# Reordering the DMA issue of a gated delta-rule layer, and its setup

### What does this kernel compute?

```python
mixed = silu(causal_depthwise_conv4(x @ W_qkv.T))       # 2048 channels
q, k, v = split(mixed)                                  # 8 key heads, 16 value heads, 64 wide
z = x @ W_z.T; beta = sigmoid(x @ W_b.T)
g = -exp(A_log) * softplus(x @ W_a.T + dt_bias)
for each token:                                         # state S: 64 x 64 per head
    S = S * exp(g)
    S = S + k (outer) ((v - S.T k) * beta)
    o = S.T q
hn = rms_norm(o * silu(z)) * norm_weight
x1 = layernorm(x + hn @ W_out.T)
# feed-forward with ternary weights (scale: mean |w|) and 8-bit activations
h  = silu(bitlinear(x1, w_gate)) * bitlinear(x1, w_up)  # 4096 wide
out = layernorm(x1 + bitlinear(h, w_down))
```

### Which lines change?

SyncE loads the first block of x and the third block of W_qkv unchanged into the weight buffers, and ScalarE and VectorE cast them. GpSimd builds its masks before it issues its loads, in another order. In each slot SyncE issues the transposes of hn before the third weight load and the load of the residual x. The first gate projection (z of tile 0) moves from slot -2 to slot -1.

```diff
+    def z_tiles(t):
+        return [0, 1] if t == -1 else [t + 2] if 0 <= t < NTT - 2 else []
...
     def sync_setup(e):
+        for i in range(2):
+            e.dma_start(out=wblk[i][:], in_=xT_d[0, :, i * 1024:(i + 1) * 1024]).then_inc(s_first[i], 16)
+        for i in range(2):
+            e.dma_start(out=wblk[2 + i][:], in_=wqkv_d[2, :, i * 1024:(i + 1) * 1024]).then_inc(s_first[2 + i], 16)
         e.dma_start(out=dtb_rep[:], in_=dtb_d.partition_broadcast(128).squeeze(1)).then_inc(s_ld0, 16)
...
         sync_w(e, t, 0)
+        sync_codes(e, t, 0)
         p = t - 2
...
         sync_w(e, t, 1)
-        sync_codes(e, t, 0)
-        if has_tile(t):
-            if t >= 2:
-                e.wait_ge(s_x1s[t % 2], 16 * (t // 2))
-            e.dma_start(out=x1t[:, (t % 2) * 1024:(t % 2 + 1) * 1024],
-                        in_=x_d[t * 128:(t + 1) * 128, :]).then_inc(s_xr[t % 2], 16)
-        sync_w(e, t, 2)
         p = t - 1
         if has_tile(p):
             e.wait_ge(s_hn, p + 1)
...
                 e.dma_start(out=hnfm[:, ic * 128:(ic + 1) * 128], in_=hn[:, ic * 128:(ic + 1) * 128],
                             transpose=True).then_inc(s_hnf, 16)
+        sync_w(e, t, 2)
+        if has_tile(t):
+            if t >= 2:
+                e.wait_ge(s_x1s[t % 2], 16 * (t // 2))
+            e.dma_start(out=x1t[:, (t % 2) * 1024:(t % 2 + 1) * 1024],
+                        in_=x_d[t * 128:(t + 1) * 128, :]).then_inc(s_xr[t % 2], 16)
         sync_codes(e, t, 1)
...
     def pool_setup(e):
...
         e.drain().then_inc(s_gc, 1)
-        pool_xload(e, 0)
-        for m in (2, 3, 4, 5):
-            pool_wqkv(e, m)
-        pool_xload(e, 1)
-        for m in (6, 7):
-            pool_wqkv(e, m)
-        e.dma_start(out=wbaT[:], in_=wba_d).then_inc(s_wba, 16)
-        e.dma_start(out=wzT[:, 0:4096], in_=wz_d[0]).then_inc(s_wz[0], 16)
-        for m in (0, 1):
-            pool_wqkv(e, m)
-        e.dma_start(out=wzT[:, 4096:8192], in_=wz_d[1]).then_inc(s_wz[1], 16)
-        for c in range(2):
-            e.dma_start(out=woutT[:, c * 4096:(c + 1) * 4096], in_=wout_d[c]).then_inc(s_wo[c], 16)
         e.memset(Umat, 1.0)
...
         e.drain().then_inc(s_gc, 1)
+        for m in (3, 4, 5, 6, 7, 0, 1):
+            pool_wqkv(e, m)
+            if m == 5:
+                e.dma_start(out=wbaT[:], in_=wba_d).then_inc(s_wba, 16)
+        pool_xload(e, 1)
+        for c in range(2):
+            e.dma_start(out=wzT[:, c * 4096:(c + 1) * 4096], in_=wz_d[c]).then_inc(s_wz[c], 16)
+        for c in range(2):
+            e.dma_start(out=woutT[:, c * 4096:(c + 1) * 4096], in_=wout_d[c]).then_inc(s_wo[c], 16)
...
     def v_setup(e):
...
+        for i in range(2):
+            e.wait_ge(s_first[2 + i], 16)
+            e.tensor_copy(out=wqkvT[:, 4096 + i * 1024:4096 + (i + 1) * 1024], in_=wblk[2 + i][:]).then_inc(s_wc, 1)
         e.wait_ge(s_cw, 16)
...
     def s_setup(e):
+        for i in range(2):
+            e.wait_ge(s_first[i], 16)
+            e.activation(out=xfm[:, i * 1024:(i + 1) * 1024], in_=wblk[i][:], func=AF.Identity).then_inc(s_xc, 1)
         e.wait_ge(s_ld0, 64)
```

More of the change, by code:

```diff
@@ L71, in build_nc @@
     s_ge = [sem("bank0_emptied"), sem("bank1_emptied")]
+    s_first = [sem("ld_first%d" % i) for i in range(4)]
+    s_xc = sem("s_first_x_cast")
+    s_wc = sem("v_first_w_cast")
     s_xg = [sem("x_feature_major0"), sem("x_feature_major1")]
@@ L311, in unit_order @@
     def unit_order(t):
-        seq = [("qkv", t, 0), ("E", t + 1, 0), ("E", t + 1, 1)] + [("tot", m, 0) for m in tot_at(t)] + [("conv", t, 0), ("kvk", t + 1, 0), ("qkv", t, 1),
-               ("ba", t, 0), ("z", t + 2, 0), ("qkv", t, 2), ("conv", t, 1), ("QK", t + 1, 0), ("QK", t + 1, 1),
-               ("conv", t, 2), ("z", t + 2, 1), ("qkv", t, 3), ("OUT", t - 1, 0), ("NT", t + 1, 0), ("OUT", t - 1, 1),
+        seq = [("qkv", t, 0), ("E", t + 1, 0), ("E", t + 1, 1)] + [("tot", m, 0) for m in tot_at(t)] + [
+               ("conv", t, 0), ("kvk", t + 1, 0), ("qkv", t, 1), ("ba", t, 0)] + [("z", tau, 0) for tau in z_tiles(t)] + [
+               ("qkv", t, 2), ("conv", t, 1), ("QK", t + 1, 0), ("QK", t + 1, 1), ("conv", t, 2)] + [
+               ("z", tau, 1) for tau in z_tiles(t)] + [
+               ("qkv", t, 3), ("OUT", t - 1, 0), ("NT", t + 1, 0), ("OUT", t - 1, 1),
                ("st", t, 0), ("conv", t, 3), ("kvv", t + 1, 0)]
@@ L554, in pool_setup, with wait_x @@
         e.drain().then_inc(s_gc, 1)
+        for m in (3, 4, 5, 6, 7, 0, 1):
[7 more added lines that the diff above has]
+            e.dma_start(out=woutT[:, c * 4096:(c + 1) * 4096], in_=wout_d[c]).then_inc(s_wo[c], 16)
+    def wait_x(e, g):
+        if g == 0:
+            e.wait_ge(s_xc, 2)
+        else:
+            e.wait_ge(s_xg[g % 2], 16 * ((g + 1) // 2))
     def pool_wqkv(e, m):
@@ L692, in u_qkv @@
         wait_bank_free(e, u)
-        e.wait_ge(s_xg[g % 2], 16 * (g // 2 + 1))
-        if g == 0:
+        wait_x(e, g)
+        if g == 0 and m == 2:
+            e.wait_ge(s_wc, 2)
+        elif g == 0:
             e.wait_ge(s_wq[m], 16)
@@ L725, in u_z @@
         wait_bank_free(e, u)
-        e.wait_ge(s_xg[(tau // 2) % 2], 16 * (tau // 4 + 1))
+        wait_x(e, tau // 2)
         if tau == 0:
@@ L965, in pe_slot @@
         u_ba(e, t)
-        u_z(e, t + 2, 0)
+        for tau in z_tiles(t):
+            u_z(e, tau, 0)
         pe_round(e, t, 4, 1)
@@ L977, in pe_slot @@
         pe_PW(e, t, 0)
-        u_z(e, t + 2, 1)
+        for tau in z_tiles(t):
+            u_z(e, tau, 1)
         pe_PW(e, t, 1)
@@ L1564, in s_slot @@
         a_w(e, t, 1)
-        a_z(e, t + 2, 0)
+        for tau in z_tiles(t):
+            a_z(e, tau, 0)
         a_round(e, t, 4, 1)
@@ L1574, in s_slot @@
         a_w(e, t, 3)
-        a_z(e, t + 2, 1)
+        for tau in z_tiles(t):
+            a_z(e, tau, 1)
         a_P(e, t)
```

### What does the profiler show before the change?

How to read it: one execution, slowest core, us unless ns; L and a number is a source line. 1 busy time by engine, 2 the same in 40 slices (tenths; PEclk the granted TensorE clock), 3 DMA queues, 4 the chain that set the end, 5 groups by cost and what they waited for, 6 DMA issues and landing times.

```text
span 3037.0 us, 79595 instructions; the slowest of 8 cores (3013.8 to 3037.0 us)
## 1 busy us (share of the span) xinstructions
PE 2628.6 (87%) x30792; PEld 1546.6 (51%) x30918; DVE 1829.3 (60%) x3055; ACT 1408.9 (46%) x1891; POOL 780.4 (26%) x728
## 2 busy tenths in 40 slices
PE   2788888888887888787646999999999999999998
PEld 1566565565565565555432444444444444444444
DVE  1267677777777777888863454445445544544553
ACT  1566666665665665665522333333333333333332
POOL 1355455455454555554420000000000000000000
PEclk7899999999999999998768999999999999999999
DMA  7324333433333433333352000000000000000000
GB/s 126 112 75 127 113 108 106 130 111 107 123 109 108 128 106 114 107 111 116 109 170 86 15 29 28 22 21 29 29 22 22 28 29 22 22 28 28 19 24 21
DMA packets 108444, 223.38 MB, mean 74 GB/s; under 512 B 48944, under 2 KB 61360, under 8 KB 107440
## 3 DMA queue, kind: packets, MB, share of 16 engines
q1 hardware_dynamic: 103904, 201.44, 20.4%
q0 software_dynamic: 4176, 16.84, 3.4%
HBM read 180.54 MB, written 46.14 MB: 75 GB/s over the span
## 4 chain that ended last, share of the span: by engine, by line
PE 65%; SPq 10%; issue 8%; DVE 8%; DMA 3%; POOL 3%; ACT 2%; DVEq 1%; POOLq 0%; ACTq 0%
PE Fp L1031 15%; PE Fp L1051 15%; PE Fp L1038 15%; SPq L467 10%; PE Gp L843 5%; PE Fp L877 3%; POOL rsm L626 3%; PE Gp L700 3%; DMA hnfm<-hn 3%; PE Gp L772 2%; PE Gp L717 2%; PE Gp L1019 2%; PE Fp L884 1%; DVE x1t L1230 1%; DVE w8o L1104 1%
## 5 line engine op out<-in xcount | busy, mean ns | idle before, releaser
L1031 PE MATMUL Fp<-wg,xqfm 128*128 128x512 fp8e4 x2048 | 485.5, 380 | 1.3 <-ACT xqfm L1593 1.3
L1038 PE MATMUL Fp<-wu,xqfm 128*128 128x512 fp8e4 x2048 | 484.9, 380 | 0.0
L1051 PE MATMUL Fp<-wd,hqfm 128*128 128x512 fp8e4 x2048 | 447.2, 379 | 0.0
L1608 ACT ACTIVATE sil<-Fp,xsc 128x512 f32<-128x512 f32 x256 | 175.8, 687 | 562.3 <-PE Fp L1031 559.2
L1347 DVE SCALAR_TENSOR_TENSOR h<-Fp,xsc,sil 128x512 f32<-128x512 f32 x256 | 191.9, 750 | 372.1 <-PE Fp L1038 369.3
L683 POOL TENSOR_TENSOR lnv<-lnv,mhalf 128x1 f32<-128x1 f32 x32 | 17.5, 548 | 1403.0 <-DVE lnv L1387 1403.0
L1038 PEld LDWEIGHTS Fp<-wu,xqfm 128*128 128x128 bf16 x2048 | 200.7, 98 | 242.8 <-issue 1.9
L1051 PEld LDWEIGHTS Fp<-wd,hqfm 128*128 128x128 bf16 x2048 | 200.3, 98 | 241.4
L700 PE MATMUL Gp<-xfm,wqkvT 128*128 128x256 bf16 x2048 | 253.7, 279 | 71.0 <-POOLq L554 38.9
L1031 PEld LDWEIGHTS Fp<-wg,xqfm 128*128 128x128 bf16 x2048 | 194.1, 98 | 207.3 <-issue 3.1
L843 PE MATMUL Gp<-woutT,hnfm 128*128 128x512 bf16 x449 | 151.1, 494 | 150.7 <-DMA hnfm<-hn 141.5
(11 more groups left out here) (177 smaller groups left out, 4411.4 us busy)
## 6 DMA issues: line engine op xcount, KB each, us to landing
wblk<-w SPq DMA_DIRECT2D x192, 512.0 KB, 4.5
x1t<-x SPq DMA_DIRECT2D x32, 512.0 KB, 4.9
x1s<-x1t SPq DMA_DIRECT2D x32, 512.0 KB, 2.9
x1g<-x1s SPq DMA_DIRECT2D x32, 512.0 KB, 3.3
out<-ot SPq DMA_DIRECT2D x32, 512.0 KB, 2.6
w8s<-w8o SPq DMA_DIRECT2D x96, 128.0 KB, 4.6
xfm<-xT POOLq DMA_DIRECT2D x16, 512.0 KB, 7.2
wqkvT<-wqkv POOLq DMA_DIRECT2D x8, 512.0 KB, 23.0
```

What stands on the lines that cost most here:

```text
L1031: r = e.matmul(psg, lhsT=xqfm[:, xb + ic * 128: xb + (ic + 1) * 128], rhs=wg8[:, ic * INNER + cc * 512: ic * INNER + (cc + 1) * 512], star ...
L1038: r = e.matmul(psu, lhsT=xqfm[:, xb + ic * 128: xb + (ic + 1) * 128], rhs=wu8[:, ic * INNER + cc * 512: ic * INNER + (cc + 1) * 512], star ...
L1051: r = e.matmul(psolA if oc == 0 else psolB, lhsT=hqfm[:, kk * 128:(kk + 1) * 128], rhs=wd8[:, kk * 1024 + oc * 512: kk * 1024 + (oc + 1) * ...
L1608: e.activation(out=sil[:, (cc % 2) * 512:(cc % 2) * 512 + 512], in_=psg, func=AF.Silu, scale=xsc[:, 4 + 2 * (t % 2):5 + 2 * (t % 2)]).then ...
```

### How fast was the old version?

| | before |
|---|---|
| time, median of 3 runs | 3041.3 us (3036.67 to 3063.05) |
| profiled execution: time, span of its slowest core | 3038.56 us, 3037.0 us |
| spans of the eight cores | 3013.8 to 3037.0 us |
| busy TensorE, VectorE, ScalarE, GpSimd | 87%, 60%, 46%, 26% of the span |
| chain that ended last, largest engines | PE 65%, SPq 10%, issue 8%, DVE 8%, DMA 3%, POOL 3% |
| busy TensorE in the first slice of 40 (76 us), in the next 18 | 2 tenths, 7 to 9 tenths |

### Did it help?

The kernel now needs 2.9% less time.

The changed kernel takes 2957.99 us (median of 4 runs, 2955.29 to 2959.16), against 3040.97 us before in the runs beside it: ratio 0.9712, 95% interval 0.9665 to 0.9759, a gain of 83 us. The profiled execution's slowest core spans 2957.1 us (before: 3037.0).

A forecast was written before the change was run, and what follows sets the result against it. The prediction took TensorE, the busiest engine in the slots and running in order, as the bound there. From 3041 us it took 87 us for the slots and 25 us for the start: 2929 us, range 2885 to 2985.

The forecast's parts named there:

- 87 in the slots: Path from hn to the output projection: TensorE's 29 waits for transposed hn each shrink by 3.0 us, 87 us in total.
- 25 at the start: Start of the first phase: with masks cut first, TensorE's 38.93 us idle wait goes; 25 us gained, between 10 and 40.
- The main cause: SyncE's list in the slots: the first transpose is issued 3.3 us after hn, behind a load wanted much later.
- 3 us for each slot: TensorE's wait before the output projection: about 3 of its 4 us go once transposes start with hn.
- The count of 29 slots: TensorE's waits for transposed hn at L843: 29 times, 115.5 us in total, each taken to lose 3.0 us.
- that TensorE would still end last at the output projection: In the slots, the remaining 1 us of waiting means TensorE still ends last at the output projection.
- The loads moved behind the transposes: SyncE's loads in the slots leave some 8 us later; requesting blocks three ahead should cover it.
- The rival in which ScalarE waits 4 us in each slot for late weight blocks: Slots: late weight loads eat the gain; with the start unchanged, about 3060 us; chance given for slower 0.02.
- the drains that GpSimd still meets: Start: GpSimd's drains in the next slot, behind the same loads, end last with weight arrival; no separate size given.
- the arrival of the attention weights: Start: once the wait for masks goes, the arrival of the remaining weights ends last; no separate size given.
- Nothing was given back later: After the first phase: no later stage gives the gain back, since the second phase starts when the first ends.

### Why was the prediction right, and where its sum was off?

The forecast was 2929 us in a range of 2885 to 2985; the kernel took 2958, a gain of 83 us where 112 were counted: 87 in the slots and 25 at the start.

**The main cause was named and is shown.** SyncE runs one list in order. In 25 of the 32 slots a weight load waited there for a buffer that VectorE frees, and behind it the first of eight transposing DMAs went out 2.9 to 5.7 us after its input, the normalized output hn of a tile, was ready. With only the order of SyncE's issues changed the kernel took 2971 us (ratio 0.978). With all of the change but that one weight load (and the store of codes that goes with it in some slots) put back ahead of the transposes it took 3029 us (0.996), and the gap from hn to the first transpose was 3 to 6 us again. The residual load, which moved too, is not part of the cause: it stayed behind the transposes in that run. The Trainium skill, "DMA: Bandwidth & Descriptors", section "SWDGE vs HWDGE vs iDMA", ties a plain transposing DMA to the hardware path of SyncE and ScalarE; every transpose in these traces is SyncE's, so they share its list with the loads.

**3 us for each slot: right in the long stretch.** In the 18 slots between tiles 5 and 23 about 51 us of gaps went and 56.4 us came, 3.1 us a slot. The surplus goes with TensorE's granted clock, 0.94 before and 0.97 after there, both means between 1.2 and 2.4 GHz; its busy time fell by 4.9 us.

**The count of 29 slots was too high.** The sum took 3.0 us off each of TensorE's 29 waits for the transposes. Four of these waits, 8.6 of the 115.5 us, lie in the first five slots, where the first transpose already went out within 0.15 us of hn. So 12 of the 87 us had no gap behind them, and none came: that stretch takes 210.1 us before and 213.3 after on the slowest core, 209.6 and 209.2 on the median of the eight.

**In the late slots, that TensorE would still end last at the output projection did not hold in all.** In the last eight slots the gap was larger, 35.2 us in sum before and 1.1 after, and only 13.5 us came back. These slots carry five or six blocks of feed-forward weights to be turned into ternary codes in place of three, two passes of VectorE each. In seven of them TensorE's wait for the transposes fell from 27.2 to 6.8 us, and its wait for the state, which VectorE writes, rose from 3.9 to 17.2 us. So it is VectorE for which TensorE then waits more. Taking away VectorE's new wait for the stores of codes with a fourth buffer moved the stretch by less than 1 us. Cutting one of its two passes there to 8 columns won 6 us on the slowest core and 10.9 us on the median of the eight, and the kernel took 2948 us. So VectorE's work lies on the path there; with less of it the wait for the stores grew by 7 us on the slowest core. Both together was not tried, so the share of each stays open.

**The loads moved behind the transposes did no harm, as assumed.** The rival in which ScalarE waits 4 us in each slot for late weight blocks (3060 us) did not come about: from 200 to 1600 us ScalarE waited 1.8 us for them in all. What came late was the store of codes that sits with those loads, and removing its wait changed nothing by itself.

**The start: 25 us counted, 12 measured.** With only the setup changed (masks before the loads, the first blocks through SyncE) the kernel took 3028 us, 12 us under the one before (ratio 0.996); the first hn came 12.4 us earlier in the whole change. The sum knew of "the drains that GpSimd still meets" and gave them too little. Before, GpSimd stood 54.0 us, to 65.87, at the first drain behind its own casting loads, the last of which landed at 65.1 us. With the masks first, that wait moved to the next drain, in the gate's softplus, and is 34.4 us. It ends at 72.75 us, and the last of the loads landed at about 72 us (the second half of W_out, issued at 14.8 us, 57.3 us to landing). With the three drains replaced by semaphores the first matmul of the state's decay, for which TensorE had stood 33.6 us, ran at 45 in place of 77 us and the kernel took 2931 us, 27 us less. So the gain that was missing at the start lay in that drain, and not in the arrival of the attention weights, which the sum had named first. Without the drain TensorE's long wait after 45 us, 10.1 us, is not for them: it stands behind ScalarE, which waits for the first block of feed-forward weights.

**Nothing was given back later, as assumed.** From the last hn to the end the two kernels take 1445.5 and 1444.6 us.

### What carries over to other kernels?

Read an issuing engine's list as a queue with waits in it: compare the moment at which a DMA's input is ready with the moment at which it is issued, slot by slot, and put an issue that may wait for a free buffer behind one whose data the busiest engine needs. Multiply by the slots that show the gap, not by all that show a wait, and ask for each kind of slot which engine ends last once it is gone. A drain on GpSimd with casting loads of its own under way cost here the time until they landed; moving work ahead of it moved the wait to the next drain, until a semaphore between the two instructions took its place.

### What did the runs show of the hardware?

A drain on GpSimd, placed after casting loads that the same engine had issued, held it until they had landed: 54.0 us before, 34.4 us after, and 0.15 us with a semaphore in its place and the same loads in flight. The gate's drain stood 0.24 to 0.43 us in its 15 later executions in the changed kernel.

VectorE's passes over the ternary blocks take 0.68 us in the median, but 52 of 192 take over 0.75 us, up to 2.65 us, and each of these ends 0.55 us after the end of an elementwise instruction of GpSimd beside it. From the changed kernel's timeline:

```profile
1207.12 0.68 DVE L1126 TENSOR_SCALAR w8o<-wcap 128x1024 fp8e4<-128x1024 bf16 x1
1207.14 2.42 POOL L685 TENSOR_TENSOR btri<-beta,tri 128x1024 bf16<-128x1024 f32 x1
1207.72 2.39 DVE L1132 TENSOR_SCALAR wcap<-wblk 128x1024 bf16<-128x1024 f32 x1
1209.53 2.34 POOL L687 TENSOR_TENSOR gtri<-gv,tri 128x1024 f32<-128x1024 f32 x1
```

L1126 starts first and takes its 0.68 us, and GpSimd's L685, 1.90 us elsewhere, takes 2.42. L1132 starts while L685 runs and ends 0.55 us after it. L687 in turn, 1.90 us elsewhere, takes 2.34. One seems to wait for the other to end. The Trainium skill, "SBUF — State Buffer", section "SBUF: two separate sides", has VectorE's two-port modes and GpSimd share one pair of ports under an exclusive lock, so that the loser blocks for the whole instruction. These rows agree with it; that these passes run in such a mode is not shown. In the kernel before such a pass stood on the path to the transposes itself:

```profile
1274.54 2.39 DVE L1110 TENSOR_SCALAR wcap<-wblk 128x1024 bf16<-128x1024 f32 x1
1277.00 0.33 SPq L415 DMA_DIRECT2D wblk<-w  x1
...
1277.96 11.13 SPq L467 DMA_TRANSPOSE hnfm<-hn  x8
```

hn had ended at 1272.22 us. The gap is 5.74 us here and 4.04 us in the next slot, where the pass in front of the weight load took 0.69 us: the difference, 1.70 us, is what this pass took longer.
